# Two edits in a decoder layer kernel on Trainium2: the rotation of the position product spread over the attention steps, and expert scores in two fp16 parts

## The edit

Two edits that share no code. In self-attention, a rotation's two products get steps of their own: of each chunk, the first product stands one step before the step where the second stands, so that every step has one. `rotation_at(g, second)` gives the step; for the next head's first chunk these are step 3 of the head before and step 0, for its second chunk steps 1 and 2 (the very first chunk's two both stand in step 0). The chunk's matmuls stand in the step of its first product. ScalarE's cast and GpSimd's low part stand one step after the second product, steps 1 and 3, and the low part now comes before the step's sum in GpSimd's queue. VectorE's waits for `uv_ready` count one sum less for the first product.

In the expert stage the scores are scaled by the tile's own unit (per token: largest score times 2^-14) and split in two fp16 parts instead of three bf16 parts; the result is scaled back in `total`. All one-hots, numbers and tables of the stage become fp16.

```diff
+SCORE_UNIT, SCORE_LEAST = 2.0 ** -14, 1e-30
-        def chunk_due(s):
-
-            h, n = divmod(s, QTILES)
-            return (h + 1) * CHUNKS + n if n < CHUNKS and h + 1 < H else None
+        def rotation_at(g, second):
+
+            k, n = divmod(g, CHUNKS)
+            return max(0, (k - 1) * QTILES + 2 * n + second - 1)
+
+        def chunks_in(s):
+
+            return tuple(g for g in range(CHUNKS, H * CHUNKS) if rotation_at(g, 0) == s)
+
+        def products_in(s):
+
+            return tuple((g, second) for g in range(CHUNKS, H * CHUNKS) for second in range(2) if rotation_at(g, second) == s)
+
+        def rounded_in(s):
+
+            return tuple(g for g in range(CHUNKS, H * CHUNKS) if rotation_at(g, 1) + 1 == s)
...
-                if chunk_due(s) is not None:
-                    sc_chunk(chunk_due(s))
+                for g in chunks_in(s):
+                    sc_chunk(g)
...
-                if s >= 1 and chunk_due(s - 1) is not None:
-                    uv_highs(chunk_due(s - 1))
+                for g in rounded_in(s):
+                    uv_highs(g)
...
-            def products(g):
-                n = g % CHUNKS
-                cols = slice(n * QT, (n + 1) * QT)
+            def product(g, second):
+                cols = slice(g % CHUNKS * QT, (g % CHUNKS + 1) * QT)
                 dve.wait_ge(a_ready, g + 1)
                 if g >= 1:
 
-                    dve.wait_ge(uv_ready, 2 * g)
-                nc.vector.tensor_tensor(r1[:, :, :], ps_a[:, :, :], trig_q[:, 0:2, cols], ALU.mult).then_inc(rot_done, 1)
-                nc.vector.tensor_tensor(r2[:, :, :], ps_a[:, :, :], trig_q[:, 1:3, cols], ALU.mult).then_inc(rot_done, 1)
+                    dve.wait_ge(uv_ready, 2 * g + second - 1)
+                nc.vector.tensor_tensor((r1, r2)[second][:, :, :], ps_a[:, :, :], trig_q[:, second:second + 2, cols],
+                                        ALU.mult).then_inc(rot_done, 1)
...
-                if chunk_due(s) is not None:
-                    products(chunk_due(s))
+                for g, second in products_in(s):
+                    product(g, second)
...
-                if chunk_due(s) is not None:
-                    combine(chunk_due(s))
-                    uv_lows(chunk_due(s))
+                for g in rounded_in(s):
+                    uv_lows(g)
+                for g, second in products_in(s):
+                    (combine_first, combine_second)[second](g)
...
+    nc.vector.max(most, val[:, :, 0])
     for h in range(FH):
         nc.vector.max_index(civ[:, h, 0:8], val[:, h, 0:8], cand[:, h, :])
         last = nc.vector.match_replace(cand[:, h, :], val[:, h, 0:8], cand[:, h, :], LOW)
     then(last, carry=True)
+    TS(unit, most[:, 0:1], SCORE_UNIT, SCORE_LEAST, ALU.mult, ALU.max)
     for h in range(FH):
         last = nc.vector.max(val[:, h, 8:16], cand[:, h, :])
     then(last, carry=True)
+    nc.vector.reciprocal(per_unit, unit)
...
-        spart = sb("f_spart", [P, 3, FH * K], BF16)
+        spart = sb("f_spart", [P, 2, FH * K], FP16)
...
-        rowhot = sb("f_rowhot", [P, P // PAIR, P, PAIR], BF16)
-        colhot = sb("f_colhot", [P, P // PAIR, NC, PAIR], BF16)
+        rowhot = sb("f_rowhot", [P, P // PAIR, P, PAIR], FP16)
+        colhot = sb("f_colhot", [P, P // PAIR, NC, PAIR], FP16)
...
-        colw = sb("f_colw", [P, 3, P // PAIR, NC, PAIR], BF16)
+        colw = sb("f_colw", [P, 2, P // PAIR, NC, PAIR], FP16)
...
-        WPARTS = 3
+        WPARTS = 2
...
-                TT(y[:, :], ps_y[:, 0:D], x2[:, t, :], ALU.add).then_inc(y_done, 1)
+                STT(out=y[:, :], in0=ps_y[:, 0:D], scalar=unit[:, t:t + 1], in1=x2[:, t, :], op0=ALU.mult, op1=ALU.add).then_inc(y_done, 1)
...
-                after(nc.gpsimd.tensor_scalar(score[:, :].rearrange("p (k h) -> p h k", h=FH), val[:, :, :], 0.0, None, ALU.max))
+                after(nc.gpsimd.tensor_scalar(score[:, :].rearrange("p (k h) -> p h k", h=FH), val[:, :, :], 0.0,
+                                              per_unit[:, t:t + 1], ALU.max, ALU.mult))
                 after(copy(spart[:, 0, :], score[:, :]))
-                after(TT(score[:, :], score[:, :], spart[:, 0, :], ALU.subtract))
-                after(copy(spart[:, 1, :], score[:, :]))
-                TT(spart[:, 2, :], score[:, :], spart[:, 1, :], ALU.subtract).then_inc(spart_ready, 1)
+                TT(spart[:, 1, :], score[:, :], spart[:, 0, :], ALU.subtract).then_inc(spart_ready, 1)
```

More of the change, by code:

```diff
@@ L606, in _ @@
             dve.wait_ge(tq_in, 16)
-            products(0)
+            product(0, 0)
+            product(0, 1)
             unit_low(5)
-            products(1)
+            product(1, 0)
+            product(1, 1)
             unit_low(6)
@@ L633, in _, with combine_first @@
         def _(pool):
-            def combine(g):
+            def combine_first(g):
                 n = g % CHUNKS
@@ L640, in combine, with combine_second @@
                 nc.gpsimd.tensor_tensor(uvf[:, n, 0, :], r1[:, 0, :], r1[:, 1, :], ALU.add).then_inc(uv_ready, 1)
+            def combine_second(g):
+                n = g % CHUNKS
                 pool.wait_ge(rot_done, 2 * g + 2)
@@ L680, in _ @@
             for g in range(CHUNKS):
-                combine(g)
+                combine_first(g)
+                combine_second(g)
                 uv_lows(g)
@@ L859, in best_sums, with ranks_of_pairs @@
     return last
-def ranks_of_pairs(nc, then, cand, val, cf, ab, val_ready):
+def ranks_of_pairs(nc, then, cand, val, cf, ab, val_ready, most, unit, per_unit):
     TS, STT = nc.vector.tensor_scalar, nc.vector.scalar_tensor_tensor
@@ L1486, in experts @@
         y = sb("f_y", [P, D])
-        identb = sb("f_identb", [P, P], BF16)
-        topf = sb("f_topf", [P, 2, K, FH], BF16)
+        identb = sb("f_identb", [P, P], FP16)
+        topf = sb("f_topf", [P, 2, K, FH], FP16)
         cf = sb("f_cf", [P, 8, FH * K])
-        ab = sb("f_ab", [P, 2, FH * K], BF16)
+        ab = sb("f_ab", [P, 2, FH * K], FP16)
         score = sb("f_score", [P, FH * K])
-        spart = sb("f_spart", [P, 3, FH * K], BF16)
+        spart = sb("f_spart", [P, 2, FH * K], FP16)
+        most = sb("f_most", [P, 8])
+        unit = sb("f_unit", [P, QTILES])
+        per_unit = sb("f_per_unit", [P, QTILES])
         minus_row = sb("f_minus_row", [P, P // 4])
[L1494 to L1498, removed]
-        rowhot = sb("f_rowhot", [P, P // PAIR, P, PAIR], BF16)
-        colhot = sb("f_colhot", [P, P // PAIR, NC, PAIR], BF16)
-        eq1 = bench[:, NC * P:].bitcast(BF16).rearrange("p (j n) -> p j n", j=K)
-        eq = (cf[:, :, :].rearrange("p a n -> p (a n)").bitcast(BF16).rearrange("p (j n) -> p j n", j=K), eq1)
-        colw = sb("f_colw", [P, 3, P // PAIR, NC, PAIR], BF16)
+        hi = sb("f_hi", [P, P], FP16)
+        col = sb("f_col", [P, P], FP16)
+        pickT = sb("f_pickT", [P, 2, P], FP16)
+        row = sb("f_row", [P, P], FP16)
+        wpart = sb("f_wpart", [P, 2, P], FP16)
+        rowhot = sb("f_rowhot", [P, P // PAIR, P, PAIR], FP16)
+        colhot = sb("f_colhot", [P, P // PAIR, NC, PAIR], FP16)
+        eq1 = bench[:, NC * P:].bitcast(FP16).rearrange("p (j n) -> p j n", j=K)
+        eq = (cf[:, :, :].rearrange("p a n -> p (a n)").bitcast(FP16).rearrange("p (j n) -> p j n", j=K), eq1)
+        colw = sb("f_colw", [P, 2, P // PAIR, NC, PAIR], FP16)
         gel = room.rearrange("p (c n) -> p c n", n=P)
@@ L1512, in experts @@
         ps_y = pb("f_ps_y", [P, HALF])
-        ps_p = ps_w[:, 0, P:3 * P].bitcast(BF16)
+        ps_p = ps_w[:, 0, P:3 * P].bitcast(FP16)
         ps_k = (ps_x[:, 0:P], ps_w[:, 0, 0:P])
@@ L1817, in _ @@
                     then(best_sums(nc, cand, val), carry=True)
-                ranks_of_pairs(nc, then, cand, val, cf, ab, val_ready)
+                ranks_of_pairs(nc, then, cand, val, cf, ab, val_ready, most[:, :], unit[:, t:t + 1], per_unit[:, t:t + 1])
                 look_up(t)
@@ L1987, in build @@
         sb("g_bench_kept", [P, BENCH])
[L1988 removed]
+        iotas = sb("g_iota", [P, FK * P + P * PAIR], FP16)
         iota = iotas[:, 0:FK * P].rearrange("p (k n) -> p k n", n=P)
@@ L2038 @@
         "f_iota": np.broadcast_to(np.concatenate([np.repeat(np.arange(FK), P), np.repeat(np.arange(P), PAIR)])
-                                  .astype(np.float32).astype(mybir.dt.np(BF16))[None], (P, FK * P + P * PAIR)),
+                                  .astype(np.float32).astype(mybir.dt.np(FP16))[None], (P, FK * P + P * PAIR)),
         "f_wqT": arr("L0_ffn_wq").T,
```

1 line of the change is left out of this document (removed).

## What the kernel has to compute

```
x = x + self_attention(layernorm(x))      # score = ((q+u)·k + shifted (q+v)·p) / 4
x = x + cross_attention(layernorm(x), ctx, mask)
x = x + experts(layernorm(x))

q = (x_norm @ wq) as (heads 8, halves 2, 128);  sim = q · keys (64 per half)
s1, i1 = top 16 of half 0;  s2, i2 = top 16 of half 1
final_scores, pk = top 16 of all s1 + s2;  final_idx = 64*i1 + i2 of those
hidden = gelu(x_norm · expert_down[final_idx]) * relu(final_scores)
out = sum over heads and picks of hidden * expert_up[final_idx]
```

## The kernel as it stood

| | us |
|---|---|
| median of 3 executions (lowest to highest) | 578.83 (578.58 to 579.55) |
| the profiled execution's own time | 580.07 |
| its span, slowest core (all cores) | 578.3 (570.1 to 578.3) |
| busy: PE, DVE, ACT, POOL | 493.9, 479.3, 352.7, 172.7 |
| mean granted TensorE clock on the slowest core | 0.941 |

### Profiler output for the unedited kernel

How to read it: one execution, slowest core, us unless ns; L and a number is a source line. 1 busy time by engine, 2 the same in 40 slices (tenths; PEclk the granted TensorE clock), 3 DMA queues, 4 the chain that set the end, 5 groups by cost and what they waited for, 6 DMA issues and landing times. The chain is left out here.

```text
span 578.3 us, 13392 instructions; the slowest of 8 cores (570.1 to 578.3 us)
## 1 busy us (share of the span) xinstructions
PE 493.9 (85%) x5070; PEld 414.7 (72%) x5070; DVE 479.3 (83%) x1611; ACT 352.7 (61%) x609; POOL 172.7 (30%) x216
## 2 busy tenths in 40 slices
PE   1989988988899888988788989489399999789978
PEld 1367877777777777777567968268398889679966
DVE  4668988988998888888778566689999999999860
ACT  2347778777777777777635552135963962872840
POOL 3056444433344333443262000010260161071040
PEclk9999999999999999999989796579699999979989
DMA  6433222211122222227379000000000000000000
GB/s 149 129 81 64 44 39 39 40 36 37 36 42 40 40 40 41 38 47 238 106 245 350 31 1 1 1 0 2 3 3 2 1 13 1 1 12 2 1 12 9
DMA packets 19772, 29.15 MB, mean 50 GB/s; under 512 B 6396, under 2 KB 14332, under 8 KB 19324
## 3 DMA queue, kind: packets, MB, share of 16 engines
q1 hardware_dynamic: 19708, 28.30, 19.0%
HBM read 18.72 MB, written 1.05 MB: 34 GB/s over the span
## 5 line engine op out<-in xcount | busy, mean ns | idle before, releaser
L302 PE MATMUL b_ps_s<-g_trig_r,b_uv 128*128 128x512 f32 x384 | 112.4, 401 | 0.6 <-DVE g_room L571 0.6
L504 DVE CUSTOM_DVE_ANT_0 b_sx<-b_ps_s,b_odd 128x512 f32<-128x512 f32 x128 | 83.0, 685 | 26.2 <-ACT b_odd L413 24.7
L424 ACT CAST b_pT<-b_ps_t 128x512 f16<-128x512 f32 x128 | 68.8, 589 | 35.2 <-PE b_ps_t L313 35.2
L417 ACT ACTIVATE b_probs<-b_sx,b_nmax 128x1024 f32<-128x1024 f32 x64 | 73.9, 1154 | 20.4 <-DVE b_nmax L508 20.4
L535 DVE TENSOR_TENSOR b_pT<-b_ps_t,b_pT 128x512 f16<-128x512 f32 x128 | 81.5, 678 | 0.1
L302 PEld LDWEIGHTS b_ps_s<-g_trig_r,b_uv 128*128 128x128 f32 x384 | 67.6, 188 | 12.1 <-DVE g_room L571 1.0
L1858 POOL TENSOR_TENSOR g_bench<-g_room,g_bench 128x512 f32<-128x512 f32 x28 | 39.5, 1443 | 105.9 <-ACT g_bench L1703 105.6
L313 PE MATMUL b_ps_t<-g_ident,b_probs 128*128 128x128 f32 x512 | 68.7, 277 | 1.4 <-DVE b_pT L535 1.3
L330 PEld LDWEIGHTS b_ps_o<-g_vr,b_pT 128*128 128x128 f16 x1024 | 29.8, 96 | 48.9 <-DVE b_pT L535 47.6
L1583 PE MATMUL f_ps_h<-g_xrT,g_dn 128*128 128x128 f32 x512 | 58.9, 276 | 2.3 <-ACT g_room L1695 2.3
L1583 PEld LDWEIGHTS f_ps_h<-g_xrT,g_dn 128*128 128x128 f32 x512 | 57.8, 192 | 3.1 <-ACT g_room L1695 2.7
(11 more groups left out here) (234 smaller groups left out, 884.9 us busy)
## 6 DMA issues: line engine op xcount, KB each, us to landing
g_ks<-g_room SPq DMA_DIRECT2D x64, 64.0 KB, 2.4
g_dn<-in_f_dnT_dram SPq DMA_DIRECT2D x1, 4096.0 KB, 18.1
g_up<-in_f_up_dram SPq DMA_DIRECT2D x1, 4096.0 KB, 29.2
g_qv<-g_km SPq DMA_DIRECT2D x64, 32.0 KB
g_bench<-in_f_wqT_dram SPq DMA_DIRECT2D x1, 2048.0 KB, 10.7
a_x<-in_x_dram SPq DMA_DIRECT2D x4, 256.0 KB, 5.1
g_qu<-g_xrT SPq DMA_DIRECT2D x32, 32.0 KB, 2.0
g_qu<-g_x SPq DMA_DIRECT2D x32, 32.0 KB, 2.0
```

The lines of the kernel that those rows point to most:

```text
L302: nc.tensor.matmul(ps_s[:, s % 2, w, :], uv[:, u, pu, w, q], trig_r[:, pt, w, :], start=(n == 0), stop=False)
L417: nc.scalar.activation(probs[:, s % 2, :], sx[:, s % 2, :], ACT.Exp, bias=nmax[:, s % 2:s % 2 + 1]).then_inc(exp_done, 1)
L424: nc.scalar.copy(pT[:, s % RING, 0, 4 * g:4 * g + 4, :], ps_t[:, g, :].rearrange("p (j n) -> p j n", j=4)).then_inc(hi_done, 1)
L504: nc.vector.tensor_tensor_reduce(out=sx[:, s % 2, n * PAIRS:(n + 1) * PAIRS], in0=ps_s[:, s % 2, 0, :], in1=odd[:, s % 2, :], scale=SCALE, ...
```

## Timing with the edit

Faster: a run takes 3.6% less time than it did.

The changed kernel took 558.07 (556.66 to 559.60, four executions) against 578.71 for the kernel before in the same rounds: a ratio of 0.9643, 95% interval 0.9615 to 0.9671, or 20.6 less. The profiled execution took 557.94, with spans from 551.3 to 556.2; core 5 is the slowest and all rows of "after" are of it where no other core is named.

What follows compares the result with a forecast made beforehand. VectorE and ScalarE were taken to pace the loop's steps, VectorE the expert stage, a chain through GpSimd its last tile. Loop 14.8 plus expert stage 5.5 gave 20.3; 580.07 - 20.3 - 1.24 = 558.5, range 552 to 568.

Steps and rivals of the forecast that it cites:

- The loop's steps: Self-attention loop: a head's four steps take 3.29, 3.77, 3.29 and 3.77, sum 14.12, against 15.38 before.
- The maximum behind GpSimd's sum: Loop: VectorE's maximum waits for GpSimd's sum in two steps a head, 0.1 each, bounds nothing to 0.75.
- Chunks at nothing: Loop: TensorE's chunk matmuls cost nothing, hidden by the cast; without that cover their steps would take 3.40.
- The stage between: Between loop and expert stage: code untouched, taken as 0, bounds -3.5 to +3 by where half clock falls.
- Tiles: Expert stage: `numbers` gains 1.5 at tile 1, 1.2 more at tile 2, 1.5 at tile 3.
- The price of the pair sums: Expert stage, tile 2: VectorE's pair sums come deeper inside GpSimd's products, charged 0.85, between 0 and 2.
- The new operations on VectorE: Expert stage: an added maximum over 8, two-operation scalar and one-column reciprocal cost 0.25, high bound 0.66.
- The end: Last weights: a third fewer matmuls in six groups save 1.3; the final `result` stays.
- rival 2: Expert stage: half clock reaches into hidden matmuls or `result`; 561.5, or 564.0 with the whole expert gain lost; chance 0.14.
- Rival 1: Loop: GpSimd's sums delay maxima up to 0.75 in two steps a head; loop saves nothing, 573.3, middling 566; chance 0.14.
- rivals 3 and 4: Loop clock falls to 0.80, 582.6, chance 0.03; fp16 products run at the float32 rate, 641, chance 0.02.
- 13/16: Loop: three or more cores in dense matmuls held at this clock share; head 15.75, kernel near 579.

Runs made afterwards that it cites:

- e5: The changed kernel with ScalarE's cast put behind the next step's copy and GpSimd's low part a step later, behind that step's maximum; 551.20, ratio 0.9529.
- e6: e5 without the added wait of GpSimd's low part for the maximum of its step; 555.63 and 560.83, no ratio.
- e7: The changed kernel with a useless GpSimd copy of 128x256 elements ahead of each chunk's first sum; 566.44, ratio 0.9784.
- e2: The kernel before with only the expert-stage edit; 573.98, ratio 0.9914.
- e4: The changed kernel with useless matmuls in TensorE's gaps before the third group of the weights of tiles 0, 2 and 3; 559.21, ratio 0.9681.
- e10: The changed kernel with e5's edit and a third, unread matmul per token in the last weights; times spread from 559.4 to 570.6.

## Review

### Why the prediction was right, and where it was off

The forecast was 558.5, the median 558.07. That they agree so closely is in part luck, as the terms show:

- **The loop's steps: right.** 3.29, 3.77, 3.29, 3.77 were forecast, 3.28 and 3.83 measured, so each long one was charged 0.06 too little; e5 shows that the two long ones are ScalarE's, with the cast.
- **The maximum behind GpSimd's sum: over-charged.** The step "I take 0.1 each" cost nothing in a steady head: the maxima took 0.22, and the head 14.22 instead of 14.32, the long steps having taken half of it back. Over the 13 heads it gave 14.7 where 13.8 was forecast, the first two and the last 1.3 where 1.0 was, together 16.0 instead of 14.8. The timing was right (sum and maximum end within 0.02), and the exclusive lock of the shared port pair in the Trainium skill (SBUF — State Buffer, SBUF: two separate sides) agrees with e6 and e7, where the maximum ended 0.02 behind GpSimd's instruction in both. Bound and rival were therefore real: a few tenths more on GpSimd took 8.9 us of the gain.
- **Chunks at nothing: right.** TensorE follows with 96% busy. In e5, where the cast no longer covers it, a step of TensorE with a chunk took 3.42 with no pause, which bears out the forecast's 3.40; VectorE's steps took 3.32 to 3.60 there.
- **The stage between: taken as nought, it took 1.2**, within the 3 that were allowed. The code there is the same in all runs, and those of the table took 107.4 (e7) to 110.9 (e2). On single cores the length goes with the clock: before, from 105.4 at 0.84 to 112.9 at 0.79, in e7 105.7 or 105.8 at 0.85 on four. So this fits where half clock falls; that the change moves it by nothing is not shown, with one traced execution of each kernel.
- **Tiles: 4.2 forecast, 5.0 over the cores.** Between the slowest cores, as the forecast reckoned, the intervals of `numbers` went from 48.66, 47.25 and 44.65 to 46.93, 46.01 and 43.10: tile 1 gave 1.73 (forecast 1.5), tile 2 1.24 (1.2), tile 3 1.55 (1.5). The price of the pair sums was 0.8 (0.85). In tile 3 the reason was right: GpSimd's first product shrank to 1.30, and the wait of VectorE grew to 2.78 as foreseen. What the forecast had not is the tile's last product, which stood behind VectorE's pair sums on three cores (2.05 on core 5). Those three have an interval of 43.1 and gained 1.55; the five without it have 42.3 to 42.5 and gained 2.2 to 2.4, and here the tiles' surplus lies. The new operations on VectorE last 0.17 (maximum), 0.15 (scalar) and 0.16 (reciprocal), together 0.48 where 0.25 was taken; tile 2's interval leaves 0.24 of it (2.28 for the two products gone, less 0.79 for the pair sums and the 1.25 that it gave).
- **The end: the step that failed.** "1.3. The final `result` stays" held for the weights (8.00 to 6.62) and not for `result`. The forecast had put this in rival 2 and, as half clock inside `result`, among the signs of being wrong, and that sign appeared. On five cores of eight, the slowest among them, `result` lost about 2 to half clock, so that the end gave nothing over the cores and cost 0.8 on the slowest.

So the loop gave 1.2 and the tiles 0.8 more than forecast, the stage between and the end 1.2 and 1.3 less. By stages the kernel gained 19.8 where 20.3 was forecast, and that the four errors cancel is luck. Rival 1 did not decide, by 0.02; rival 2 took the end's gain and no more; rivals 3 and 4 did not happen: clock 1.00 in all eight loops, and fp16 products of 2048 at 1.22 with 1.22 in bf16 before. By the 13/16 that the prediction takes from the Trainium skill (TensorE: Matmul & The Clock Gate, Seeing it yourself) the kernel would have ended near 579; no traced execution here had TensorE below 1.00 in the loop. Three executions without a trace (604.74 and 608.67 of the kernel before, 602.37 of e6) had four cores each with a mean clock of 0.78 to 0.81 over their whole span, and what the clock was in their loop is not known.

What stays open is what decides whether a core gets half clock in `result`. It came after pauses of TensorE, in e4 after short ones, but e4 and e10 show that neither filling a pause nor longer weights settles where it ends.

### What to carry to other kernels

Write each engine's way through a step as a sum of durations and look for the step where one engine has the work that another lacks: moving an instruction by one step was worth 16 us here, and the next move, that of the cast, 7.9 more. Where two engines' instructions end within hundredths of each other, ask what a third of a microsecond would cost before adding work there. Count the gain of a stage that follows a pause of TensorE only as far as the clock behind it allows: its matmuls may be done sooner and the next ones start at half clock.

### What the hardware showed that was not expected

A mere copy of 0.40 us on GpSimd, in no data path of the loop, cost the kernel 8.4 us (558.07 to 566.44) by way of two maxima a head that normally take 0.22 each. The small matmuls of the weights bear half clock nearly free (64 of them took 1.87 at a granted 0.50, from 529.42 on, and 1.75 at 1.00, from 477.97 on), while `result` loses the full half of it (14.05 to 16.21 with some 4 us of it). And identical instruction streams on the eight cores ended 2 to 3 us apart in the last 40 us, by the clock alone.
